# A new whole order, new places of TensorE's unread products, and two weight blocks whose high halves GpSimd copies itself

## Chip, cores and metric

One Trainium2 chip, all 8 of its cores, each on its own two of the 16 graphs. The metric is the device time of the slowest core in microseconds (us). There is no traffic between cores; the weights are read by all.

## What is computed

Each graph has 512 nodes of 256 features and a 512x512 adjacency. Four blocks follow each other; ahead of each the input is layer-normed and rectified, behind each it is added back.

```python
h = relu(layernorm(x)); x = x + L0(h, adj)   # 8 heads of 32: softmax(q k' masked) v, relu, @ Wo
h = relu(layernorm(x)); x = x + L1(h, adj)   # 3 layers: additive attention, layernorm, 256->1024->256 MLP with gelu, layernorm
h = relu(layernorm(x)); x = x + L2(h, adj)   # bilinear attention over one head, elu
h = relu(layernorm(x)); x = x + L3(h, adj)   # additive attention over one head, elu
```

## The kernel before

**Streams and threads.** A core's two graphs are two streams, s = 0 and 1. Everything that an engine does is cut into small steps, and the steps belong to 20 threads (the list `threads`): thread 0 and 1 are the later parts of the two streams (layers L1 to L3, 211 steps each), 2 the score products of L0, 3 their exponentials, 4 the products with the values ("weigh"), 5 the row products, 6 the row maxima, 7 the transposes of the maxima, 8 the sums and the output projection, 9 to 12 the fronts of the streams (query, key, value, masks), 13 the product of the L2 weights, 14 GpSimd's splits of weights, 15 its cast DMAs, 16 an addition of a bias, 17 the self masks, 18 the head stacks that SP brings, 19 SP's loads.

**The order.** `ORDER` is a string of 828 characters, one per step, in base 36: the character names the thread whose next step comes. Every engine's program is woven by the same string (`weave`), and each engine runs its own part strictly in that order; semaphores only hold it back. So the string decides what TensorE, VectorE, ScalarE, GpSimd and SP have in front of them when something is late. `after_tiles` makes GpSimd's cast DMAs and SP's loads wait for as many exponentials as the string has ahead of them.

**TensorE in L0.** Four kinds of product share the head of the program (up to about 144 us). A row product (`rows`, L918) uses 32 rows of the array for one head (32x128 weights); four neighbouring tiles a to a+3 lie in four different groups of 32 rows and write four different banks (`row_tile`, `SB4`). A step of the thread issues two of them; VectorE takes each bank with a maximum (L1678). A score product (`score`, L940 and L946) uses 97 and then 128 rows, the first six tiles 96 rows and small 16-row products. A weigh step (`weigh`, L1009) has four fp32 products side by side in four groups of 32 columns, for the values and again for the ones. All the rest is 128x128: projections, transposes, and later the MLP (`up`, `down`), the attention (`turned`, L1196, and the weigh of the later layers) and the transposes of the normed tiles (`turn(s, u)`, L481).

**Unread products.** `WARM` gives, for places in TensorE's program, a number of 128x512 products whose result nobody reads (`warm`, L464). They stand in the order ahead of the named step and run whether TensorE would have waited there or not. There are 115.

**Weights.** The kernel multiplies fp32 matrices as fp16 high and low halves in three products (`mm3`, L457 to L459). For the L1 blocks (W_UP, W_UP+1, W_UP+2 for the first MLP matrix, W_DOWN and so on for the second) SP loads the fp32 block into a slot (`load_weight`, L639), GpSimd issues a DMA that reads the block again from HBM and casts it into the high half (`cast_block`, L755), and GpSimd's `split` subtracts that half from the fp32 slot into the low half (L762), in pieces of 128x512 for the first three blocks and of 128x256 behind them. `w_lo` counts the pieces. VectorE may write `mask_self` (L577), whose memory is W_UP's slot, only when W_UP is split; SP may load W_UP+1 only when W_DOWN is split; the first `up` waits for W_DOWN too.

```python
def split(blk, c):
    hi, lo, src = piece(blk, c)
    pool.wait_ge(loaded[KIND[blk]], 16 * LOADS_TO[blk])
    pool.wait_ge(cast[KIND[blk]], 16 * CASTS_TO[blk])
    nc.gpsimd.tensor_tensor(lo, src, hi, ALU.subtract).then_inc(w_lo, 1)
```

Of the kernel before, what the change touches and what calls it, by code (L numbers as in the profile page):

```python
# [38 lines left out]
L1N = 3  # L39
# [10 lines left out]
W_L0, W_TAIL, W_UP, W_DOWN = 0, 1, 2, 5  # L50
# [19 lines left out]
WARM = {("rank", 1, 1): 6, ("rank", 1, 2): 3, ("row", 0): 2, ("row", 1): 8, ("row", 13): 2, ("row", 15): 2,  # L70
        ("row", 4): 3, ("row", 9): 2, ("score", 6): 1, ("score", 9): 1, ("turn", 0, 2): 7, ("turn", 0, 9): 1,
        ("turned", 0, 0, 1): 1, ("turned", 0, 1, 0): 3, ("turned", 0, 1, 2): 1, ("turned", 0, 2, 1): 10,
        ("turned", 0, 2, 2): 1, ("turned", 0, 3, 0): 5, ("turned", 0, 4, 1): 1, ("turned", 0, 4, 3): 1,
        ("turned", 1, 1, 0): 3, ("turned", 1, 1, 1): 1, ("turned", 1, 2, 0): 1, ("turned", 1, 2, 1): 1,
        ("turned", 1, 3, 0): 3, ("turned", 1, 4, 3): 2, ("up", 1, 2, 1): 3, ("weigh", 0, 1, 0): 14,
        ("weigh", 0, 1, 1): 1, ("weigh", 0, 1, 2): 3, ("weigh", 0, 2, 0): 7, ("weigh", 0, 2, 1): 12,
        ("weigh", 0, 4, 3): 2, ("weigh", 1, 4, 0): 1}
# [9 lines left out]
ORDER = ("a5b5b5669j66695a6b6c65ac6a665966669665c56aa9fa5773c665225323352c6224656c3223ij52",  # L87
         "bc93532j325i3cc6636666666cc2fcccc7c62c5i67c3c4cc6356cc2236542352526e265336435626",
         "53486262656i834j6f6875666e32378283252528b2333634e25b583663226d3d2ee34j2253656266",
         "6d66364i343e323jd3763jd22782284ed2d2e823338d38j283h423jf2d83h823333332422482022h",  # L90
         "20408342e3h33e2032f24022388228332330330280e8408000404008880088808f00808001011011",
         "0000110g100111e0e10000e010111010gge0e11g10ef1001000100100g000110111e111101111101",
         "1e10e1e1e111e1e1e11111000101010000101e111001010e011011101e101101100100000000e000",
         "100e00000000e01000001001e1011111111g101011g1e101e11111111e1001011110001000101111",
         "00100110011ege11011101011000e000010010000000000000000110000001011111011111011111",
         "11111111001111110101000100000010000101001010011101111100111111111101010000101000",
         "0101101101101001101011111111")


def build(nc, x, adj, Wq, Wk, Wv, Wo, attn_w, attn_b, W1, b1, W2, b2, g1, beta1, g2, beta2,  # L100
          L2W, L2b, L2attn, L3W, L3a, out):
    ctx = ExitStack()
    with ctx:
# [100 lines left out]
        def sem(name):  # L204
            return ctx.enter_context(nc.semaphore(name))
# [5 lines left out]
        cast = {kind: sem(f"cast_{kind}") for kind in ("tail", "up", "down")}  # L211
        l0_hi, l0_lo, w_lo = (sem(n) for n in ("l0_hi", "l0_lo", "w_lo"))
# [53 lines left out]
        KIND = {W_TAIL: "tail"} | {W_UP + l: "up" for l in range(L1N)} | {W_DOWN + l: "down" for l in range(L1N)}  # L266
        LOADS_TO = {W_TAIL: 2} | {blk + l: l + 1 for blk in (W_UP, W_DOWN) for l in range(L1N)}
        CASTS_TO = LOADS_TO | {W_TAIL: 1}
# [59 lines left out]
        cast_steps = 7 * [""]  # L328
# [126 lines left out]
        def tensor_parts(pe, free):  # L455
# [10 lines left out]
            def keep_warm(bank, *place):  # L466

                warm(bank, WARM.get(place, 0))

# [154 lines left out]
        with nc.Block() as block:  # L624
# [127 lines left out]
            def _(pool):  # L752
# [5 lines left out]
                def split(blk, c):  # L758
                    hi, lo, src = piece(blk, c)
                    pool.wait_ge(loaded[KIND[blk]], 16 * LOADS_TO[blk])  # L760
                    pool.wait_ge(cast[KIND[blk]], 16 * CASTS_TO[blk])
                    nc.gpsimd.tensor_tensor(lo, src, hi, ALU.subtract).then_inc(w_lo, 1)  # L762
# [12 lines left out]
                def heads():  # L775
# [53 lines left out]
                    def casts():  # L829
                        early = ((W_TAIL, 2, L3W), (W_UP, 0, W1[0]), (W_DOWN, 0, W2[0]), (W_UP + 1, 0, W1[1]))  # L830
# [10 lines left out]
                        yield  # L841
                        cast_block(W_DOWN + 2, 0, W2[2])
# [1246 lines left out]
```

## Time and profile before

| | us |
|---|---|
| median of 3 runs | 434.19 (433.81 to 434.54) |
| the profiled execution's own time | 433.8 |
| its span on the slowest core (core 5) | 432.1 |
| spans of the 8 cores | 425.5 to 432.1 |
| busy in the span: TensorE, VectorE, ScalarE, GpSimd | 401.1, 307.0, 255.7, 115.1 |

The span runs from the first to the last instruction of the slowest core; 1.7 us of the execution lie outside it. TensorE's busy time counts the latency of a product, so it says where the engine had nothing in flight, not how well it was used; what a product costs in a stream is read from the distance of its start to the next start. PEclk is the clock that TensorE was granted: 1.00 is 2.4 GHz and 0.50 is 1.2 GHz, so a stretch at 0.68 was partly at either.

### The profile page before, as it was taken

The numbers are of one execution on the slowest core, as the hardware profiler recorded it, in microseconds if no ns is written. First come the engines' busy times: TensorE is split into PE (matmuls) and PEld (weight loads), VectorE is DVE, ScalarE is ACT, GpSimd is POOL, SyncE is SP. The second block draws the span as 40 slices with busy tenths as digits, with TensorE's granted clock in tenths as the row PEclk, the third lists the DMA queues.
The fourth block names the chain that finished last, engine by engine and source line by source line (L and its number), as shares of the span: only waits on it lengthen the run. The fifth ranks groups of instructions, "written<-read, shape, count | busy, mean of one in ns | idle before, by whom it ended". The sixth has DMA issues, their size and how long they took to land. (4 is left out here: it accounts for less than half of the span.)

```text
span 432.1 us, 7937 instructions; the slowest of 8 cores (425.5 to 432.1 us)
## 1 busy us (share of the span) xinstructions
PE 401.1 (93%) x2797; PEld 251.5 (58%) x2797; DVE 307.0 (71%) x910; ACT 255.7 (59%) x459; POOL 115.1 (27%) x148
## 2 busy tenths in 40 slices
PE   6999999999999689999899999999999998999785
PEld 6344343345337356756576766757666674767674
DVE  4796658532846964796997678699738559979777
ACT  3244445655586389546767554857655546675785
POOL 5550101330413316731322423024310300221000
PEclk9995999899999779999999999999999999999898
DMA  8673374265823203421000200000000000000002
GB/s 222 163 191 74 99 190 118 33 170 101 149 87 49 49 1 99 49 58 42 2 1 2 80 18 2 0 2 1 3 2 0 2 2 1 2 0 2 2 0 99
DMA packets 22808, 23.38 MB, mean 54 GB/s; under 512 B 7136, under 2 KB 18544, under 8 KB 22512
## 3 DMA queue, kind: packets, MB, share of 16 engines
q1 hardware_dynamic: 18432, 19.57, 16.3%
q0 software_dynamic: 4208, 3.28, 5.8%
q8 instruction: 23, 0.38, 0.4%
q14 instruction: 17, 0.14, 0.1%
q10 hardware_dynamic: 128, 0.02, 0.0%
HBM read 22.96 MB, written 3.15 MB: 60 GB/s over the span
## 5 line engine op out<-in xcount | busy, mean ns | idle before, releaser
L1910 DVE TENSOR_TENSOR arena<-g_full,arena 128x512 f16<-128x512 f32 x48 | 34.1, 717 | 47.1 <-ACT g_full L1560 33.2
L1560 ACT ACTIVATE arena<-U,b_col 128x512 f16<-128x512 f32 x48 | 33.0, 687 | 37.3 <-PE U L459 33.5
L1392 ACT ACTIVATE arena<-U 128x512 f32<-128x512 f32 x64 | 36.2, 598 | 30.0 <-PE U L946 29.9
L457 PE MATMUL Y<-weights_hi,arena 128*128 128x256 f16 x192 | 52.3, 273 | 0.5 <-DVE arena L1910 0.5
L438 POOL TENSOR_TENSOR rstd<-ve,minus_half 128x4 f32<-128x4 f32 x20 | 22.2, 1112 | 114.9 <-DVE mean_neg L591 114.8
L459 PE MATMUL Y<-weights_hi,arena 128*128 128x256 f16 x192 | 52.3, 273 | 0.0
L458 PE MATMUL Y<-weights_lo,arena 128*128 128x256 f16 x192 | 52.3, 273 | 0.0
L457 PE MATMUL U<-hT_hi,weights_hi 128*128 128x512 f16 x112 | 43.7, 390 | 3.5 <-DVE hT_lo L1650 2.2
L457 PE MATMUL G<-arena 128*128 128x256 f16 x160 | 43.7, 273 | 2.5 <-DVE arena L1955 1.5
L458 PE MATMUL G<-arena 128*128 128x256 f16 x160 | 43.6, 273 | 0.0
L459 PE MATMUL G<-arena 128*128 128x256 f16 x160 | 43.6, 273 | 0.0
L458 PE MATMUL U<-hT_lo,weights_hi 128*128 128x512 f16 x112 | 43.5, 388 | 0.0
L459 PE MATMUL U<-hT_hi,weights_lo 128*128 128x512 f16 x112 | 43.5, 388 | 0.0
L762 POOL TENSOR_TENSOR weights_lo<-arena,weights_hi 128x256 f16<-128x256 f32 (+1 forms) x32 | 26.6, 852 | 28.5 <-DMA arena<-in_L_gnn_W 28.5
L1560 ACT ACTIVATE g_full<-U,b_col 128x512 f32<-128x512 f32 x48 | 32.8, 683 | 0.0
L867 POOL TENSOR_TENSOR arena<-arena 128x256 f16<-128x256 f32 x24 | 15.4, 672 | 63.8 <-DVE less_top L1840 63.8
L1196 PE MATMUL P<-ident,probs 128*128 128x128 f32 x160 | 24.3, 282 | 6.3 <-DVE small L1829 3.4
L1857 DVE TENSOR_TENSOR arena<-P,arena 128x512 f16<-128x512 f32 x40 | 27.0, 684 | 3.5 <-ACT arena L1535 3.3
L1196 PEld LDWEIGHTS P<-ident,probs 128*128 128x128 f32 x160 | 19.1, 145 | 12.5 <-DVE arena L1857 5.4
L1535 ACT ACTIVATE arena<-P 128x512 f16<-128x512 f32 x40 | 23.3, 590 | 5.0 <-PE P L1196 4.8
L946 PE MATMUL U<-probs,ident_bf 128*128 128x512 bf16 x64 | 25.7, 402 | 0.0
L755 POOL DMA_DIRECT2D weights_hi<-in_L_gnn_W x7 | 6.1, 867 | 67.3 <-ACT arena L1392 48.7
(292 smaller groups left out, 977.3 us busy)
## 6 DMA issues: line engine op xcount, KB each, us to landing
arena<-in_L_gnn_W SPq DMA_DIRECT2D x5, 1024.0 KB, 5.5
weights_hi<-in_L_gnn_W POOLq DMA_DIRECT2D x6, 512.0 KB, 6.6
qk_parts<-arena SPq DMA_DIRECT2D x8, 256.0 KB, 3.0
arena<-qk_parts SPq DMA_DIRECT2D x12, 128.0 KB, 4.0
z<-in_adj SPq DMA_DIRECT2D x1, 1024.0 KB, 9.3
probs<-in_adj SPq DMA_DIRECT2D x1, 1024.0 KB, 8.5
mask_self<-in_L_gnn_W SPq DMA_DIRECT2D x1, 1024.0 KB, 5.4
out<-x SPq DMA_DIRECT2D x4, 256.0 KB, 2.1
```

What stands on the lines that cost most here:

```text
L438: nc.gpsimd.tensor_tensor(rstd[:, s, :], ve[:, s, :], minus_half[:, :], ALU.pow)\
L457: nc.tensor.matmul(dst, ah, bh, start=start, stop=False, skip_group_check=True)
L458: nc.tensor.matmul(dst, ah, bl, start=False, stop=False, skip_group_check=True)
L459: return nc.tensor.matmul(dst, al, bh, start=False, stop=stop, skip_group_check=True)
L762: nc.gpsimd.tensor_tensor(lo, src, hi, ALU.subtract).then_inc(w_lo, 1)
L946: nc.tensor.matmul(bank[:, :], ident_bf[:, :], MASK_T[s][:, j, :], start=False, stop=True, skip_group_check=True).then_inc(sT_ps, 1)
L1196: last = nc.tensor.transpose(PB[t % 2][:, j * P:j * P + P], PR[:, s, t, j * P:j * P + P], ident[:, :])
L1392: nc.scalar.activation(PT[:, i % (2 * HG), :], U[i % 2][:, :], ACT.Exp, scale=SCALE)\
L1535: nc.scalar.activation(PTH[:, t, :], PB[t % 2][:, :], ACT.Copy).then_inc(pt_hi[s], 1)
L1560: nc.scalar.activation(dst, U[c % 2][:, :], ACT.Gelu, bias=b1_col[:, l, c:c + 1]).then_inc(g_ready[s], 1)
L1857: v.tensor_tensor(PTL[:, i, :], PB[i % 2][:, :], PTH[:, i, :], ALU.subtract)\
L1910: v.tensor_tensor(GL[:, c % RING, :], G32[:, c % 2, :], GH[:, c % RING, :], ALU.subtract)\
```

## The change

The order string is another one of 826 characters, the table of unread products has other places and sums to 135 in place of 115. For the blocks W_UP and W_DOWN GpSimd makes the high half itself, by a `tensor_copy` of each of the eight 128x512 pieces from the fp32 slot ahead of its subtraction, with a semaphore of its own between the two; the two cast DMAs of these blocks and their two steps go. Ahead of the last cast DMA, that of W_DOWN+2, stands a new wait for the one of W_DOWN+1.

```diff
--- before.py
+++ after.py
@@ -67,14 +67,15 @@
 WARM_UP = 14
 WARM_TURN = 5
 RING = 4
-WARM = {("rank", 1, 1): 6, ("rank", 1, 2): 3, ("row", 0): 2, ("row", 1): 8, ("row", 13): 2, ("row", 15): 2,
-        ("row", 4): 3, ("row", 9): 2, ("score", 6): 1, ("score", 9): 1, ("turn", 0, 2): 7, ("turn", 0, 9): 1,
-        ("turned", 0, 0, 1): 1, ("turned", 0, 1, 0): 3, ("turned", 0, 1, 2): 1, ("turned", 0, 2, 1): 10,
-        ("turned", 0, 2, 2): 1, ("turned", 0, 3, 0): 5, ("turned", 0, 4, 1): 1, ("turned", 0, 4, 3): 1,
-        ("turned", 1, 1, 0): 3, ("turned", 1, 1, 1): 1, ("turned", 1, 2, 0): 1, ("turned", 1, 2, 1): 1,
-        ("turned", 1, 3, 0): 3, ("turned", 1, 4, 3): 2, ("up", 1, 2, 1): 3, ("weigh", 0, 1, 0): 14,
-        ("weigh", 0, 1, 1): 1, ("weigh", 0, 1, 2): 3, ("weigh", 0, 2, 0): 7, ("weigh", 0, 2, 1): 12,
-        ("weigh", 0, 4, 3): 2, ("weigh", 1, 4, 0): 1}
+WARM = {("rank", 1, 0): 7, ("rank", 1, 1): 2, ("row", 0): 7, ("row", 10): 1, ("row", 11): 3, ("row", 13): 3,
+        ("row", 2): 1, ("row", 8): 1, ("score", 0): 1, ("score", 8): 1, ("turn", 0, 2): 8, ("turn", 1, 2): 1,
+        ("turn", 1, 8): 1, ("turn", 1, 9): 4, ("turned", 0, 1, 0): 5, ("turned", 0, 1, 3): 7,
+        ("turned", 0, 2, 0): 2, ("turned", 0, 2, 1): 4, ("turned", 0, 2, 2): 10, ("turned", 0, 3, 0): 1,
+        ("turned", 0, 4, 0): 2, ("turned", 1, 0, 0): 2, ("turned", 1, 0, 1): 1, ("turned", 1, 0, 2): 1,
+        ("turned", 1, 1, 1): 1, ("turned", 1, 2, 1): 1, ("turned", 1, 3, 1): 3, ("up", 0, 0, 0): 4,
+        ("up", 0, 0, 1): 5, ("up", 1, 0, 1): 3, ("up", 1, 1, 1): 3, ("up", 1, 2, 0): 4, ("up", 1, 2, 1): 2,
+        ("weigh", 0, 1, 0): 8, ("weigh", 0, 1, 1): 1, ("weigh", 0, 1, 2): 7, ("weigh", 0, 2, 1): 14,
+        ("weigh", 1, 0, 1): 1, ("weigh", 1, 2, 1): 1, ("weigh", 1, 4, 0): 1}
 WA_PARTS = 2 * ND * 2
 CONSTS = 3 + 3 * ND + L1N + 1
 DOTS = 2 * 4
@@ -84,17 +85,17 @@
 
 
 
-ORDER = ("a5b5b5669j66695a6b6c65ac6a665966669665c56aa9fa5773c665225323352c6224656c3223ij52",
-         "bc93532j325i3cc6636666666cc2fcccc7c62c5i67c3c4cc6356cc2236542352526e265336435626",
-         "53486262656i834j6f6875666e32378283252528b2333634e25b583663226d3d2ee34j2253656266",
-         "6d66364i343e323jd3763jd22782284ed2d2e823338d38j283h423jf2d83h823333332422482022h",
-         "20408342e3h33e2032f24022388228332330330280e8408000404008880088808f00808001011011",
-         "0000110g100111e0e10000e010111010gge0e11g10ef1001000100100g000110111e111101111101",
-         "1e10e1e1e111e1e1e11111000101010000101e111001010e011011101e101101100100000000e000",
-         "100e00000000e01000001001e1011111111g101011g1e101e11111111e1001011110001000101111",
-         "00100110011ege11011101011000e000010010000000000000000110000001011111011111011111",
-         "11111111001111110101000100000010000101001010011101111100111111111101010000101000",
-         "0101101101101001101011111111")
+ORDER = ("b6655a965b66669a6c6a59959ab555aa56ja66676c6725653i6936c233225c262c3645c6f62jb336",
+         "623c53232666666e5j654262icc3ccc33cic265236ccc7j7cci6ciccc6666326e62563e542554365",
+         "243e65663625238822565362668332842872855428e25562373233fjjjj3b632366e2b3d46662h32",
+         "d55323e2333364262jdd6462d36377632832248483e3283dh232d22d88d433e8322823338e244220",
+         "23840388223823f2330h0833203243822e23300204084040008h80008f0888800008800101010000",
+         "001101100011111000001111010011fe10101000g00100010e1010111111100e1111ge1110111111",
+         "10011111110010010001011e1100e1010011e01e110e1e11001ee11000g00000001e00ee10eg0000",
+         "00e0e0e00g00e100010001e10e111111e011111110111e101111110101111100001000101e110110",
+         "e010010g11110111001110000000eg10000001000000000001000g00010011111111111011111101",
+         "11111101111011110001001000010100000000011001011111101101111111111000000100100101",
+         "01101011101010101011111111")
 
 
 def build(nc, x, adj, Wq, Wk, Wv, Wo, attn_w, attn_b, W1, b1, W2, b2, g1, beta1, g2, beta2,
@@ -209,7 +210,7 @@
 
         loaded = {kind: sem(f"loaded_{kind}") for kind in ("q", "k", "vo", "l2w", "tail", "up", "down")}
         cast = {kind: sem(f"cast_{kind}") for kind in ("tail", "up", "down")}
-        l0_hi, l0_lo, w_lo = (sem(n) for n in ("l0_hi", "l0_lo", "w_lo"))
+        l0_hi, l0_lo, w_hi, w_lo = (sem(n) for n in ("l0_hi", "l0_lo", "w_hi", "w_lo"))
         query_ps, query_half, query_hi, query_lo = (
             sem(n) for n in ("query_ps", "query_half", "query_hi", "query_lo"))
         const_ready, ident_ready, seed_ready, g2_ready, c_add_done = (
@@ -265,7 +266,8 @@
             SLOT[blk] = arena[:, 2048:4096]
         KIND = {W_TAIL: "tail"} | {W_UP + l: "up" for l in range(L1N)} | {W_DOWN + l: "down" for l in range(L1N)}
         LOADS_TO = {W_TAIL: 2} | {blk + l: l + 1 for blk in (W_UP, W_DOWN) for l in range(L1N)}
-        CASTS_TO = LOADS_TO | {W_TAIL: 1}
+        OWN_CAST = (W_UP, W_DOWN)
+        CASTS_TO = {W_TAIL: 1} | {blk + l: l for blk in OWN_CAST for l in range(1, L1N)}
         HALVED = LATE[1:]
         PIECES = [(W_TAIL, 2)] + [(blk, c) for blk in (W_UP, W_DOWN, W_UP + 1) for c in range(4)] \
             + [(blk, c) for blk in HALVED for c in range(8)]
@@ -325,7 +327,7 @@
             + [c for letter in "ppgg" for c in steps(letter, "", "")] + steps("p", "", "p", "")
         query_steps = steps("p", "", "", "G", "G", "G", "G", "", "")
         split_steps = (len(PIECES) + 1) * [""]
-        cast_steps = 7 * [""]
+        cast_steps = 5 * [""]
         beta_steps = STREAMS * NT * [""]
         copy_steps = STREAMS * steps("", "")
 
@@ -758,7 +760,11 @@
                 def split(blk, c):
                     hi, lo, src = piece(blk, c)
                     pool.wait_ge(loaded[KIND[blk]], 16 * LOADS_TO[blk])
-                    pool.wait_ge(cast[KIND[blk]], 16 * CASTS_TO[blk])
+                    if blk in OWN_CAST:
+                        nc.gpsimd.tensor_copy(hi, src).then_inc(w_hi, 1)
+                        pool.wait_ge(w_hi, OWN_CAST.index(blk) * 4 + c + 1)
+                    else:
+                        pool.wait_ge(cast[KIND[blk]], 16 * CASTS_TO[blk])
                     nc.gpsimd.tensor_tensor(lo, src, hi, ALU.subtract).then_inc(w_lo, 1)
 
                 def lower_front(w):
@@ -827,7 +833,7 @@
                                 yield
 
                     def casts():
-                        early = ((W_TAIL, 2, L3W), (W_UP, 0, W1[0]), (W_DOWN, 0, W2[0]), (W_UP + 1, 0, W1[1]))
+                        early = ((W_TAIL, 2, L3W), (W_UP + 1, 0, W1[1]))
                         for k, block in enumerate(early):
                             after_tiles(pool, CASTS, k)
                             cast_block(*block)
@@ -839,6 +845,7 @@
                         pool.wait_ge(o_lo[1], 2)
                         cast_block(W_UP + 2, 0, W1[2])
                         yield
+                        pool.wait_ge(cast["down"], 16 * CASTS_TO[W_DOWN + 1])
                         cast_block(W_DOWN + 2, 0, W2[2])
                         yield
```

## Rows read from the trace of the kernel before

**Rows 1.** Spans and mean granted TensorE clock of each core

```profile
core 3: 430.8 us, clock 0.975
...
core 5: 432.1 us, clock 0.966
core 6: 426.1 us, clock 0.986
```

**Rows 2.** TensorE of core 5: first and last score product, turn(0,2), turn(1,2)

```profile
30.97 0.39 PE L940 MATMUL U<-arena 96*128 96x512 f16 x1
...
126.70 0.38 PE L940 MATMUL U<-weights_hi,weights_lo 97*128 97x512 f16 x1
...
144.36 1.09 PE L481 MATMUL G<-ident,y 128*128 128x128 f32 x8 [0.85 <-POOL y L449]
...
181.46 1.06 PE L481 MATMUL U<-ident,y 128*128 128x128 f32 x8
```

**Rows 3.** The same four places on core 6

```profile
31.29 0.39 PE L940 MATMUL U<-arena 96*128 96x512 f16 x1
...
120.82 0.38 PE L940 MATMUL U<-weights_hi,weights_lo 97*128 97x512 f16 x1
...
138.48 1.09 PE L481 MATMUL G<-ident,y 128*128 128x128 f32 x8 [0.85 <-POOL y L449]
...
175.56 1.07 PE L481 MATMUL U<-ident,y 128*128 128x128 f32 x8
```

**Rows 4.** Core 5: length; busy PE, PEld, DVE, ACT, POOL; PEclk, DMA share, GB/s

```profile
15.00:36.00 21.00, 20.30 (x118) 8.52 (x119) 19.42 (x62) 8.40 (x14) 8.70 (x8) 0.95 0.74 174
44.00:144.00 100.00, 98.03 (x665) 44.49 (x661) 58.32 (x176) 56.29 (x106) 24.83 (x32) 0.98 0.51 110
144.40:181.50 37.10, 31.72 (x209) 20.83 (x210) 25.56 (x79) 27.49 (x42) 16.16 (x20) 0.86 0.21 43
181.50:402.00 220.50, 208.66 (x1520) 146.66 (x1519) 171.71 (x519) 134.37 (x238) 56.22 (x71) 1.00 0.04 11
```

**Rows 5.** TensorE between scores, a pair of row products and a weigh step

```profile
60.58 0.38 PE L940 MATMUL U<-arena 97*128 97x512 f16 x1
60.79 0.38 PE L946 MATMUL U<-probs,ident_bf 128*128 128x512 bf16 x1
61.10 0.39 PE L918 MATMUL P<-arena 32*128 32x512 f16 x2
61.42 1.06 PE L1009 MATMUL Y<-arena,tT 128*32 128x512 f32 x8
```

**Rows 6.** TensorE where four row products stand side by side

```profile
83.78 0.39 PE L918 MATMUL P<-arena 32*128 32x512 f16 x2
...
84.11 0.39 PE L940 MATMUL U<-arena 97*128 97x512 f16 x1
```

**Rows 7.** VectorE: two of four maxima behind the row products of rows 6

```profile
84.20 0.69 DVE L1678 CUSTOM_DVE_ANT_0 weights_hi<-P,mask 128x512 bf16<-128x512 f32 x1 [4.87 <-PE G L918]
...
84.82 0.69 DVE L1678 CUSTOM_DVE_ANT_0 weights_lo<-P,mask 128x512 bf16<-128x512 f32 x1
```

**Rows 8.** GpSimd: a small cast, one cast DMA, splits of W_UP and W_DOWN

```profile
1.81 0.29 POOL L784 CAST ident_bf<-ident 128x128 bf16<-128x128 f32 x1
...
70.16 0.92 POOL L755 DMA_DIRECT2D weights_hi<-in_L_gnn_W  x1 [16.69 <-ACT arena L1392]
75.33 4.49 POOL L762 TENSOR_TENSOR weights_lo<-mask_self,weights_hi 128x512 f16<-128x512 f32 x4 [4.25 <-DMA mask_self<-in_L_gnn_W]
93.55 3.38 POOL L762 TENSOR_TENSOR weights_lo<-arena,weights_hi 128x512 f16<-128x512 f32 x3 [13.73 <-DMA arena<-in_L_gnn_W]
```

**Rows 9.** VectorE's copy of the first self mask

```profile
103.96 0.69 DVE L577 COPY mask_self<-mask 128x2048 bf16<-128x2048 bf16 x1
```

**Rows 10.** TensorE of core 3: the first score product

```profile
35.19 0.39 PE L940 MATMUL U<-arena 96*128 96x512 f16 x1
```

## The prediction

> **What bounds the kernel now.** The cores were read first [rows 1]: the metric is core 5, 432.1 us, and core 6 needs 426.1 us for the same program. The granted clock goes with it, 0.966 against 0.986. So part of the time is not in the order at all, and the question is where the cores part. The starts of four fixed places tell it [rows 2, 3]. From the first to the last score product core 5 takes 126.70 - 30.97 = 95.7 us and core 6 takes 89.5 us: all of the 6 us between them lie there. From there to turn(0,2) both take 17.7 us, and from turn(0,2) to turn(1,2) both take 37.1 us. The other cores have these two times within 0.2 us as well. In the first stretch TensorE's clock therefore sets the pace, in the last it does not: there core 5 had a granted clock of 0.86 [rows 4] and lost nothing by it.
>
> The busy times by stretch [rows 4] fit. Up to 36 us VectorE is busy 19.4 of 21 us with the masks and the first maxima: it leads and TensorE's row products follow. From 44 to 144 us TensorE is busy 98.0 of 100 us and VectorE 58.3: TensorE is the bound. From 144.4 to 181.5 us TensorE idles 5.4 of 37.1 us while one stream alone waits for norms, gelus and maxima. From 181.5 to 402 us it idles 11.8 of 220.5 us: nearly full, though some of that is unread products.
>
> **What one place in TensorE's queue costs.** The starts of successive products [rows 5]: between two products that use 97 or more rows and 128 columns it is 0.21 us for 512 columns, 0.22 between others of the kind. From such a product to a pair of row products it is 0.31 us, and from the pair, which works for 0.22, to the weigh step 0.32. A change into or out of 32-row or 32-column shape costs 0.09 to 0.10 us above the product itself. I take 0.095. From the pair at 83.78 to the score at 84.11 four row products take 0.33 us [rows 6], as long as the two at 61.10: four that stand side by side cost one product, 0.22 us, not two. An unread product is another 128x512 product: 0.22 us when nothing else is late.
>
> **The order, part by part.** I walked both strings through the list of threads and wrote down TensorE's steps. Counted between the first weigh step and turn(0,2), the TensorE-bound part:
> - Costly changes of shape fall from 62 to 50: 12 x 0.095 = 1.1 us less.
> - The row products 24 to 63 stand in 13 sets in place of 18, since four neighbours now more often stand together: 5 x 0.22 = 1.1 us less.
> - Ahead of the first weigh step 3 more costly changes and one or two sets go. VectorE leads there, so I price them at nothing. That cover gone, they are worth up to 3 x 0.095 + 0.22 = 0.5 us.
>
> The grouped rows need all four banks free, and VectorE takes 0.62 us from one maximum to the next [rows 7]. In 44 to 144 us it idles 41.7 us, so I count no new wait; if the four banks are late at each of the five new sets by a whole maximum, 5 x 0.62 = 3.1 us come back. That is the other end of the bound.
>
> **The unread products.** Ahead of turn(0,2) they go from 29 to 26. Those three are worth 0.7 us if they were late work and nothing if they filled a wait; 19 of the old ones stand ahead of the first score, where VectorE leads, so nothing is taken. Between turn(0,2) and turn(1,2) there were none and there are 22 now: 22 x 0.22 = 4.8 us of work in a stretch where TensorE idles 5.4 us and where its clock mattered nothing. I price them at nothing, with the idle time as their cover. Uncovered they cost 4.8 us. Behind turn(1,2) there are 87 for 86; 0.2 us at most.
>
> **The later order.** Behind turn(1,2) the products are the same and only their sequence differs. Nothing in the trace prices a sequence. The bounds are the waits that it can win, half of the 11.8 us idle there being generous, and the same on the other side. The two strings have the same skeleton (eight pairs of `up` and `down` in turns, stream 1 half a layer behind), so the nearest row is that of the same work in the same way: no change. I widen the range by 1 to 2 us for it.
>
> **GpSimd.** Two cast DMAs go, 0.92 us of its time for the one shown [rows 8] and about as much for the other, and with them 2 MB of reading from HBM. Eight copies of 128x512 come. The nearest rows are the 128x128 cast of 0.29 us, four times which is 1.2 us, and the subtraction of the same piece, 4.49 / 4 = 1.12 us. I take 1.1: 9 us, 7 net. For W_UP the data is there at 75.3 us; copies and subtractions end at 84.4, and the first one who waits for it, VectorE's mask copy, comes at 103.96 [rows 9]. In the new string W_UP's load also stands 6 exponentials earlier, but behind SP's last two stack steps, which wait for the bounce of stream 1, so I count no lead. For W_DOWN three pieces start at 93.55 and end 3.3 us later than now, about 100 us. The last piece ends 1.1 us later, and with it the load of W_UP+1, whose pieces come more than 10 us behind. Nothing queued on GpSimd behind these pieces, a norm's power and its y tile, is due within the 3 us. GpSimd is busy 24.8 of 100 us here [rows 4]. Cost nothing; without the cover 1.1 us. Two added waits, on its own copy and on the cast of W_DOWN+1, are for things long done or its own predecessor. A gain from less DMA traffic: the DMA share is 0.51, and TensorE waits for no transfer in the stretch. Nothing.
>
> **The sum.** 1.1 + 1.1 = 2.2 us less. The profiled execution took 433.8 us, 1.7 of them around the span; 433.8 - 2.2 = 431.6. The median of the runs stands 0.4 above it: 434.2 - 2.2 = 432.0 us.
>
> **If only the sets pay.** A 97-row product follows a 128-row one and is followed by one at 0.21 us, with no surcharge, and only next to 32-row or 32-column products are there 0.095 us [rows 5]. If these 0.095 us were not the change of shape but stood ahead of any such product, sparing changes would win nothing: the sum is the sets' 1.1 us and the time 433.1. The surcharge behind the pair, ahead of a product of another shape, speaks against it; 0.03. The Trainium skill, page TensorE: Matmul & The Clock Gate, in its part 3 on packing small matmuls, says that a weight load overlaps a matmul in flight only when its row group differs; by that, each load that shares rows with its predecessor would be exposed, grouped or not. The trace disagrees for the 128-row products.
>
> **Rivals.**
> (a) More than the sum is won, 0.25. Core 5 is 6.2 us behind core 6 by its clock in the scores. If the new order leaves no low clock there, core 3 becomes the slowest with 430.8 us, since its first score comes at 35.2 us in place of 31.0 [rows 10]. That is 1.3 us more, 430.7. If half of the 5.4 us idle behind turn(0,2) goes too, 434.2 - 2.2 - 1.3 - 2.4 = 428.3. For it: the order there is drawn anew and the grouped rows leave fewer thin places. Against: the six 16-row scores and the weigh steps, next to which core 5's clock fell, are all still there.
> (b) The grouped rows wait for VectorE and give back what they save, 0.14: 434.2 us. Against it are VectorE's 41.7 idle us; for it, that four maxima take 2.5 us.
> (c) Slower, 0.12: the 22 unread products behind turn(0,2). If the new order has real work ready there, they stand ahead of it: 4.8 - 2.2 = 2.6 more, 436.7 us. It decides from 10 of the 22 on the path (10 x 0.22 = 2.2).
> (d) Slower, 0.08: the low clock of core 5's scores meets the late start of core 3, by chance. 430.8 - 2.2 + 6.2 = 434.8 of span, 2.7 above now, 436.9 us.
> That the change doesn't do what it says is in (b): the rows then don't run four at a time.
>
> **How the numbers follow.** The forecast has 0.38, the sets alone 0.03, (a) 0.25: faster by over 0.2% (0.9 us, about what a measurement of this kernel can tell from no change) 0.66. Within it, (b), 0.14. Slower, (c) and (d), 0.20. The range goes from just inside (a)'s end to (c)'s, 428.5 to 436.7; the forecast's own, with 1 us either way for the later order, is 431 to 433.
>
> **What would show it.** Right: from first to last score product some 2 us less on a core whose clock stays at 1.00; sets of four at L918 with 0.33 us to the next start and no gap in them; 37 us or less from turn(0,2) to turn(1,2), with L464 in it and hardly idle; GpSimd's W_UP and W_DOWN pieces done ahead of L577. Wrong: idle time at L918 ended by nmin; the stretch behind turn(0,2) longer than 37.1 us; a low clock between 30 and 80 us on the slowest core; behind turn(1,2) more than 1 us of difference either way, which would say that the sequence itself is worth more than the parts that I can price.

## The result and the profile after

The changed kernel takes 427.63 us (median of 4 runs), the kernel before 434.29 us on the same chip: ratio 0.9841, 95% interval 0.9821 to 0.986. That is 6.7 us less. The sum forecast 2.2, and the range ended at 428.5. One of the four runs took 451.34 us, all cores of one die being slower at a lower clock; the ratio leaves it out.

The cores first, as before [rows 1]: the mean clock is now above 0.99 on all of them, and the slowest is core 3.

```profile
core 2: 422.4 us, clock 0.995
core 3: 424.9 us, clock 0.991
...
core 6: 421.8 us, clock 0.993
```

The four fixed places on TensorE of core 3 in the kernel after, to be read against [rows 2, 3] (L947 is the score product, L483 the transposes of `turn`):

```profile
32.46 0.38 PE L947 MATMUL U<-arena 96*128 96x512 f16 x1 [0.19 <-ACT tops L1422]
...
119.33 0.39 PE L947 MATMUL U<-weights_hi,weights_lo 97*128 97x512 f16 x1
...
137.09 1.09 PE L483 MATMUL G<-ident,y 128*128 128x128 f32 x8 [0.63 <-POOL y L451]
...
174.89 1.04 PE L483 MATMUL U<-ident,y 128*128 128x128 f32 x8
```

From the first to the last score product it is 119.33 - 32.46 = 86.9 us, and it is 86.9 us on all eight cores. Before it was 89.5 on the four cores whose clock held and 91.9 to 95.7 on the others. From there to turn(0,2) it is 17.8 us (17.7), from turn(0,2) to turn(1,2) 37.8 (37.1). The windows of the same core, to be read against [rows 4]:

```profile
15.00:36.00 21.00, 20.22 (x126) 9.08 (x124) 18.92 (x59) 9.01 (x15) 9.59 (x9) 1.00 0.60 175
44.00:140.00 96.00, 93.89 (x660) 43.89 (x659) 57.85 (x179) 56.55 (x107) 28.08 (x39) 1.00 0.48 104
137.20:175.00 37.80, 33.97 (x237) 22.75 (x238) 24.40 (x79) 27.30 (x42) 8.61 (x11) 1.00 0.12 15
```

PEclk is 1.00 in each. In the third TensorE idles 3.8 us in place of 5.4, with the unread products in it, and the stretch is 0.7 us longer all the same.

The four row products of a group do run side by side. On core 5 after, the first group behind a score takes 31.17 - 30.84 = 0.33 us, as the prediction took it:

```profile
30.84 0.39 PE L925 MATMUL G<-arena 32*128 32x512 f16 x2
30.85 0.39 PE L925 MATMUL P<-arena 32*128 32x512 f16 x2
31.17 0.39 PE L947 MATMUL U<-arena 96*128 96x512 f16 x1
```

Not every group does: the one at 41.56 us takes 0.59, its last product waiting for VectorE.

Adding up stretches gives two sums. **A core whose clock held in both kernels**, core 6 before (span 426.1) and core 6 after (421.8), the times of the other cores with a held clock being the same within 0.3 us: first score product 1.6 us earlier on cores with equal first transposes, scores 2.6 shorter, turn(0,2) to turn(1,2) 0.7 longer, the layers behind it (205.1 to 205.4 us before, 204.0 to 204.5 after) 0.9 shorter, the end 0.4 longer: about 4 us less (4.3 on core 6). The 205 us run from turn(1,2) to the last block but one of the transposes of normed tiles. **The slowest core**: core 5 before, core 3 after, 432.1 - 424.9 = 7.2 us less, of which the score stretch is 95.7 - 86.9 = 8.8. The other 6.2 of these 8.8 are the clock that core 5 lost; core 3 gives 1.5 back by its late start, 32.5 in place of 31.0.

**Two falls, not one.** The 6.2 us come from two places. Core 5 ran at 1.2 GHz from 33.8 to 44.1 us, at the first scores, and once more from 78.2 to 81.6 us. The second fall alone costs 1.6 us on core 5 of e3 and core 3 of e1 (scores of 91.1 in place of 89.5 us); so the first costs some 4.6. Core 1 of before had only the second, from 74.1 to 77.5 us, and its scores took 91.9 us:

```profile
74.00:84.00 10.00, 10.00 (x70) 3.92 (x68) 4.17 (x13) 5.81 (x10) 1.10 (x1) 0.83 0.04 7
```

In the profiles of programs with before's head the second fall struck 6 of 24 cores, and it struck one core each of e8 and e9. In the six profiles with the change's head it is on none of 48. No experiment isolates what removed it.

**Where the clock fell.** First core 5 of the kernel before, in its fall at the first score products. Then core 3 of the changed kernel in a second profile of it (e14): the stretch ahead of the fall and the fall itself:

```profile
33.80:44.00 10.20, 10.20 (x46) 3.97 (x45) 5.36 (x11) 3.59 (x6) 0.00 (x0) 0.50 0.28 73
```

```profile
15.00:31.00 16.00, 15.23 (x97) 6.80 (x95) 15.81 (x51) 6.70 (x12) 7.77 (x7) 1.00 0.70 192
31.70:41.90 10.20, 10.20 (x45) 4.17 (x47) 6.44 (x15) 4.56 (x8) 0.96 (x1) 0.50 0.43 76
```

TensorE was busy in all 10.20 us of both falls and yet had 0.50, which is 1.2 GHz. The fall of the changed kernel has 45 products where core 6 of its first profile, with its clock, has 71 in the same time:

```profile
15.00:31.00 16.00, 14.97 (x96) 6.75 (x94) 15.64 (x52) 6.70 (x12) 7.77 (x7) 1.00 0.71 206
31.70:41.90 10.20, 10.14 (x71) 4.06 (x74) 9.06 (x22) 6.59 (x12) 0.96 (x1) 1.00 0.30 65
```

Ahead of the fall the core that fell had been busier (15.23 us of 16) than the one that did not (14.97). So the busy share does not tell which core will fall; that part stays open. The Trainium skill, page TensorE: Matmul & The Clock Gate, in the section Why this matters for your kernels, counts idle gaps between bursts of matmuls as what drops the rate in the middle of a kernel. The trace disagrees here: the only wait of core 5 in the 10 us ahead of its fall is this one, of half a microsecond.

```profile
PE G L918 <- DVE nmin L1678: 0.5, 1, 0.5
```

Idle time ahead is not without weight, though: e17 below idles 1.05 us more of 11.6 us ahead of this place, in waits of at most 0.8 us, and falls on all eight cores.

**The start.** TensorE of core 1 before (L459 the end of a projection, L918 row products, L970 transposes of the maxima, L940 first score), and of core 2 after (L925, L977, L947). Both have their first transposes at 9.2 us:

```profile
29.79 0.27 PE L459 MATMUL U<-weights_hi,hT_lo 128*128 128x256 f16 x1
29.99 0.39 PE L918 MATMUL P<-arena 32*128 32x512 f16 x2
30.31 0.28 PE L970 MATMUL G<-ident,nmin 128*16 128x128 f32 x1
30.52 0.81 PE L918 MATMUL G<-arena 32*128 32x512 f16 x2
31.26 0.39 PE L940 MATMUL U<-arena 96*128 96x512 f16 x1
```

```profile
28.26 0.39 PE L925 MATMUL P<-arena 32*128 32x512 f16 x2
29.06 0.27 PE L977 MATMUL G<-ident,nmin 128*16 128x128 f32 x1 [0.41 <-DVE nmin L1685]
29.17 0.38 PE L466 MATMUL U<-weights_hi 128*128 128x512 f16 x1
29.73 0.38 PE L947 MATMUL U<-arena 96*128 96x512 f16 x1 [0.19 <-ACT tops L1422]
```

VectorE of the same two cores: its waits on row products up to 31 us, and the read of the sixteenth maximum, the last that the transposes need. Before:

```profile
DVE weights_hi L1678 <- PE P L918: 1.1, 2, 0.7
```

```profile
21.60 0.69 DVE L1678 CUSTOM_DVE_ANT_0 weights_hi<-G,mask 128x512 bf16<-128x512 f32 x1 [0.41 <-PE P L918]
...
29.66 0.08 DVE L1678 DVE_READ_ACCUMULATOR2_ANT nmin<- 128x1 f32 x1
```

After, where no wait of VectorE on a row product stands ahead of 31 us:

```profile
28.83 0.08 DVE L1685 DVE_READ_ACCUMULATOR2_ANT nmin<- 128x1 f32 x1
```

The 1.1 us are one wait of 0.41 ahead of the maximum at 21.60 and one of 0.67 that ends at 30.41, behind the sixteenth, so only the first of them delays the transposes. The first maximum starts at 17.2 us in both. Of two maxima in a row the second starts 0.61 us behind the first where nothing is late; in the kernel before four of the sixteen start later than that, each within 0.04 us of the end of its row product: 0.09, 0.14, 0.50 and 0.08 us, 0.81 in all. After the change none does. So the sixteenth comes 0.83 us earlier; the transposes stand 0.15 us behind its end in place of 0.57, since TensorE no longer has a projection in front of them; and the first score stands 0.67 behind the transposes in place of 0.95. 0.83 + 0.42 + 0.28 = 1.53, the whole of 31.26 - 29.73.

**GpSimd** of core 3 after: copy and subtraction of the first and the last piece of W_UP, and of W_DOWN; the row with the mask copy is VectorE's:

```profile
64.27 0.61 POOL L764 CAST weights_hi<-mask_self 128x512 f16<-128x512 f32 x1 [14.26 <-DMA mask_self<-in_L_gnn_W]
64.96 1.16 POOL L768 TENSOR_TENSOR weights_lo<-mask_self,weights_hi 128x512 f16<-128x512 f32 x1
...
70.34 1.16 POOL L768 TENSOR_TENSOR weights_lo<-mask_self,weights_hi 128x512 f16<-128x512 f32 x1
...
84.37 0.60 POOL L764 CAST weights_hi<-arena 128x512 f16<-128x512 f32 x1 [7.73 <-DMA arena<-in_L_gnn_W]
...
91.42 1.16 POOL L768 TENSOR_TENSOR weights_lo<-arena,weights_hi 128x512 f16<-128x512 f32 x1
```

```profile
L579 DVE COPY mask_self<-mask x2: 687/690/693, 77.0 to 113.1; 128x2048 bf16<-128x2048 bf16 x2
```

A copy takes 0.61 us, not 1.1; W_UP is split at 70.34 + 1.16 = 71.5, ahead of its first reader at 77.0, and W_DOWN at 92.6, where about 100 was taken.

### The profile page after: what moved, and what is told of

It reads as the page before. It is cut to its first block and busy times, and to the rows that moved or that the text cites. A ratio compares the mean times of both kernels' runs of the same rounds, so it can differ in the third digit from the quotient of the medians.

```text
span 424.9 us, 7974 instructions; the slowest of 8 cores (421.8 to 424.9 us)
## 1 busy us (share of the span) xinstructions
PE 396.0 (93%) x2817; PEld 252.1 (59%) x2817; DVE 305.9 (72%) x910; ACT 254.5 (60%) x459; POOL 116.5 (27%) x154
## 5 line engine op out<-in xcount | busy, mean ns | idle before, releaser
L440 POOL TENSOR_TENSOR rstd<-ve,minus_half 128x4 f32<-128x4 f32 x20 | 20.9, 1046 | 115.5 <-DVE mean_neg L593 115.3
L459 PE MATMUL Y<-weights_hi,arena 128*128 128x256 f16 x192 | 52.3, 273 | 0.0
L459 PE MATMUL G<-arena 128*128 128x256 f16 x160 | 43.7, 273 | 3.9 <-DVE arena L1962 1.7
L459 PE MATMUL U<-hT_hi,weights_hi 128*128 128x512 f16 x112 | 42.5, 380 | 2.7 <-DVE hT_lo L1657 1.3
L461 PE MATMUL U<-hT_hi,weights_lo 128*128 128x512 f16 x112 | 42.4, 379 | 0.0
L460 PE MATMUL U<-hT_lo,weights_hi 128*128 128x512 f16 x112 | 42.4, 379 | 0.0
L953 PE MATMUL U<-probs,ident_bf 128*128 128x512 bf16 x64 | 24.4, 381 | 0.0
L1533 ACT ACTIVATE probs<-probs,less_top 128x512 f32<-128x512 f32 x32 | 22.9, 717 | 0.0
```

The costliest lines, as they stand in the source:

```text
L459: nc.tensor.matmul(dst, ah, bh, start=start, stop=False, skip_group_check=True)
L460: nc.tensor.matmul(dst, ah, bl, start=False, stop=False, skip_group_check=True)
L461: return nc.tensor.matmul(dst, al, bh, start=False, stop=stop, skip_group_check=True)
L953: nc.tensor.matmul(bank[:, :], ident_bf[:, :], MASK_T[s][:, j, :], start=False, stop=True, skip_group_check=True).then_inc(sT_ps, 1)
L1533: nc.scalar.activation(PR[:, s, t, :], PR[:, s, t, :], ACT.Exp, bias=less_top[:, s, t:t + 1], accum_out=RSUM[:, s, 0, t:t + 1]).then_inc(p ...
```

## The experiments

The experiments ran in four groups, each on one chip together with the kernel before (e1 to e4; e5, e6, e8, e9; e7, e11 to e13; e14 to e17), and each ratio is to the kernel before on that chip. Low clock is counted as cores of the profiled run whose clock falls to 1.2 GHz between 25 and 40 us; "scores" is the first to the last score product on the cores whose clock holds throughout it; where no core's did, the low clock is named beside the figure. The second fall, at 72 to 79 us, is not in the last column.

| label | us | ratio, 95% interval | scores | cores low |
|---|---|---|---|---|
| before | 434.29 | | 89.5 | 3 |
| the change | 427.63 | 0.984 [0.982, 0.986] | 86.9 | 0 |
| e1_copies_alone | 434.3 | 1.003 [0.999, 1.007] | 89.5 | 2 |
| e2_head_of_after | 427.06 | 0.989 [0.982, 0.996] | 86.9 | 0 |
| e3_rest_of_after | 433.7 | 1.001 [0.998, 1.004] | 89.5 | 1 |
| e4_no_fill_after_turn02 | 428.44 | 0.992 [0.988, 0.996] | 86.9 | 0 |
| e5_grouped_rows_only | 440.29 | 1.017 [1.008, 1.026] | 93.7 (low at 59.5) | 7 |
| e6_after_ungrouped | 432.35 | 0.999 [0.996, 1.002] | 89.1 | 4 |
| e7_filled_first_scores | 431.26 | 0.996 [0.994, 0.998] | 90.6 | 0 |
| e8_after_to_first_score | 433.15 | 1.002 [0.998, 1.005] | 89.5 | 4 |
| e9_after_to_first_weigh | 429.9 | 0.994 [0.990, 0.999] | 89.5 | 0 |
| e11_first_group_into_before | 434.41 | 1.004 [1.001, 1.007] | 89.9 | 2 |
| e12_first_group_undone | 430.77 | 0.994 [0.991, 0.997] | 87.3 | 3 |
| e13_longer_warm_up | 426.6 | 0.989 [0.984, 0.994] | 86.9 | 1 |
| e14_change_again | 427.44 | 0.986 [0.982, 0.991] | 86.9 | 2 |
| e15_two_sure_scores | 426.82 | 0.987 [0.982, 0.993] | 87.5 | 0 |
| e16_before_in_the_middle | 427.08 | 0.987 [0.979, 0.995] | 86.9 | 1 |
| e17_fewer_early_products | 431.64 | 0.996 [0.993, 1.000] | 86.9 (low at 26.0, 3.4 us) | 8 |

In the diffs BEFORE is the order string of before without its two steps `f`, which the dropped cast DMAs leave over, and AFTER that of the change. The unread products go with their part of the order. All kernels have GpSimd's own copies.

### Which part carries the gain

```diff
 e1_copies_alone
-ORDER = AFTER
+ORDER = BEFORE
-WARM = (the change's)
+WARM = (before's)
```

> GpSimd's copies with the order and the unread products of before (only the two steps of the dropped cast DMAs are taken out of the string). If the order makes the gain (theory H): the time of before, 434.2 us, first to last score product 89.5 us on a core whose clock stays up and 92 to 96 us on some that lose it. If less DMA traffic or an earlier W_UP makes it (theory G): 428 to 431 us, with the first score earlier or the scores' 89.5 us shorter. If the low clock of before was a matter of the chip's moment (theory C): no core loses its clock in the scores in this run either, and the slowest core has 430.8 or less.

No gain. The copies and the 2 MB less of reading are worth nothing, as priced. The low clock is still there: cores 2 and 5 need 95.7 us for the scores. The slowest core and the fastest:

```profile
core 5: 432.6 us, clock 0.966
...
core 7: 425.7 us, clock 0.986
```

```diff
 e2_head_of_after, cut at turn(0,2)
-ORDER = AFTER
+ORDER = AFTER[:394] + BEFORE[394:]
 e3_rest_of_after
-ORDER = AFTER
+ORDER = BEFORE[:394] + AFTER[394:]
```

> The change's order and unread products up to turn(0,2), those of before behind it. H: nearly all of the gain is here: 427 to 428.5 us, 86.9 us from first to last score on all cores, no low clock in it. The later order (theory L, that the new order behind turn(0,2) wins as well): 429.5 us or more. From turn(0,2) to turn(1,2) 37.1 us as before, by H.

> The order and unread products of before up to turn(0,2), the change's behind it. H: 434 us, low clocks in the scores on some cores as before, 37.8 us from turn(0,2) to turn(1,2). L: 432 us or less.

The head alone has the whole gain, 86.9 us on all eight cores; the rest alone has none. In the rest, 0.7 us lost between turn(0,2) and turn(1,2) stand against some 0.9 won behind it.

```diff
 e4_no_fill_after_turn02: the places between turn(0,2) and turn(1,2)
-WARM = {("rank", 1, 0): 7, ..., ("turn", 1, 2): 1, ("turned", 1, 0, 0): 2, ("turned", 1, 0, 1): 1,
-        ("turned", 1, 0, 2): 1, ("up", 0, 0, 0): 4, ("up", 0, 0, 1): 5, ("weigh", 1, 0, 1): 1, ...}
```

> The change without its 22 unread products between turn(0,2) and turn(1,2); nothing that is read is left out. If they stand wholly in waits: the same 427.6 us and the same 37.8 us for the stretch, at a lower clock. If part of them is ahead of real work: the stretch falls to 37.1 us or below and the whole by 0.5 to 1 us. If they keep up a clock that matters there: the stretch gets longer by 1 us or more.

Without these 22 products the stretch is not shorter than 37.8 but 38.0 to 39.3 us. Core 1 of that kernel, the stretch and the next:

```profile
134.40:173.80 39.40, 33.34 (x216) 21.85 (x217) 24.35 (x79) 27.39 (x42) 8.70 (x11) 0.87 0.14 16
173.80:378.00 204.20, 196.21 (x1394) 136.07 (x1393) 158.22 (x476) 123.44 (x215) 60.89 (x77) 1.00 0.06 17
```

The clock is 0.87 and the stretch takes 39.3 us, 1.5 more than in the change, where core 5 of before had 0.86 [rows 4] and lost nothing. So in the new order the clock counts in this stretch, and the unread products hold it at 1.00. That it is the order shows in e16, next: with before's order here the clock falls within this stretch on all eight cores, for 3.4 or 6.8 us, and it takes 37.1 us all the same (37.3 on one).

```diff
 e16_before_in_the_middle: before's order from turn(0,2) to turn(1,2), the change's behind it, no unread products between
-ORDER = AFTER
+ORDER = AFTER[:394] + (before's steps up to turn(1,2)) + (the change's behind it)
```

> The change with the order and the lack of unread products of before between turn(0,2) and turn(1,2), where before took 37.1 and the change 37.8 us. If the stretches are independent: 0.7 us less on every core, fastest core 420.8 us, with the later stretch at 204.2 us. If the change's later order needs its own middle: 205 us there and no gain.

The stretch is 37.1 us again, as before; behind it 204.4 to 204.8 us in place of 204.0 to 204.5 give half of that back. A quiet core gains 0.4 us at most, which the median doesn't resolve: not told apart from the change.

### Grouped row products

```diff
 e6_after_ungrouped: five of the new groups, rows 18 to 21, 28 to 31, 34 to 37, 48 to 51, 52 to 55; the first of them
-...6c6725653i6936c233225c26...
+...6c672563i6936c2533225c26...
```

> The change with five of its groups of four undone, by putting the second pair behind the next score or weigh step: 5 sets and 7 costly changes more. S: 86.9 + 5 x 0.22 + 7 x 0.095 = 88.7 us from first to last score, 429.4 us in all if the clock stays up. If the grouping keeps the clock up: low clocks between 30 and 80 us come back on some cores, 3 to 6 us more on them, 432 us or more. W: the stretch stays at 87 us.

```diff
 e12_first_group_undone: the same edit, that of rows 18 to 21 alone
-...6c6725653i6936c233225c26...
+...6c672563i6936c2533225c26...
```

> The change with only its group 18-21 undone: 20-21 goes behind the second score product. B: low clocks at 30 to 34 us come back on some cores and cost them 4 to 6 us, 430 to 433 us; on the others first to last score is 87.3 us, 0.4 more than the change (one set, two costly changes). If the group is not what keeps the clock: 427.6 to 428 us and no core with a low clock in the scores.

By the prediction's prices e6 has 5 sets and 7 costly changes more, 5 x 0.22 + 7 x 0.095 = 1.8 us: measured 2.2 on the four cores whose clock held. e12 has one set and two changes more, 0.22 + 0.19 = 0.4: measured 0.4. So undoing groups in the new order bears the sum's prices out. But the other cores lose 4.4 us more by their clock. Core 2 of e12 ahead of the fall and in it:

```profile
15.00:31.00 16.00, 15.41 (x94) 7.11 (x93) 15.12 (x47) 7.23 (x11) 9.11 (x8) 1.00 0.65 182
33.90:44.10 10.20, 10.20 (x45) 4.18 (x48) 6.12 (x13) 4.56 (x8) 0.96 (x1) 0.50 0.33 70
```

```diff
 e5_grouped_rows_only: before with six groups pulled together; the first of them, rows 18 to 21, ahead of the first score
-...5773c665225323352c...
+...5773c665522323352c...
 e11_first_group_into_before: before with rows 18 to 21 together behind the first score
-...5773c665225323352c...
+...5773c662552323352c...
```

> The order and unread products of before (with GpSimd's copies), and only six of the row steps pulled up next to the one ahead, so that the row products 18-21, 28-31, 34-37, 38-41, 48-51 and 52-55 go four at a time: 11 costly changes of shape and 6 sets fewer than before. Theory S (the sum of the prediction): first to last score 89.5 - 11 x 0.095 - 6 x 0.22 = 87.1 us where the clock stays up. If the grouping is also what keeps the clock up: no core with a low clock between 30 and 80 us and 430 us or less. If the low clock comes from elsewhere (the first scores): some cores still lose 3 to 6 us, and the whole is 431 to 432 us. Rival W: rows wait for VectorE's maxima, 88.5 us or more.

> The order and unread products of before (with the copies), and only the row products 18-21 put together behind the first score product, as the change has them (before: 18-19 ahead of it, 20-21 behind the second). Theory B (the low clock of the first scores comes from how thinly TensorE works there, and this group thickens it): no low clock between 30 and 45 us; that at 72 to 79 us may stay on a core or two, worth 1.7 us; 430 us or less. If the group is not enough: low clocks at 33 us on some cores as before, 432 to 434 us.

e5 is 1.7% slower. TensorE of core 1, the group ahead of the first score:

```profile
31.02 0.39 PE L917 MATMUL P<-arena 32*128 32x512 f16 x1
32.28 0.38 PE L917 MATMUL P<-arena 32*128 32x512 f16 x1 [0.87 <-DVE nmin L1677]
32.59 0.39 PE L939 MATMUL U<-arena 96*128 96x512 f16 x1
```

This is rival (b)'s wait: where VectorE has no lead to give, the fourth product of a group waits 0.87 us for its bank. The first score comes 1.3 us later (32.59), and seven cores lose their clock for up to 13.7 us. Behind the first score the waits go on. Core 1 has the shortest scores of the eight, 93.7 us, where the sum's prices give 87.1, and one fall of 3.4 us is not enough to account for that. Its longest wait for VectorE is in front of a projection:

```profile
PE P L451 <- DVE nmin L1677: 1.9, 1, 1.9
```

So the prices hold only where the banks are free, and in the old order with six groups they are not.

Core 0 of e5, 30 to 46 us, PEclk 0.59:

```profile
30.00:46.00 16.00, 15.09 (x65) 5.83 (x67) 9.03 (x21) 5.89 (x11) 0.00 (x0) 0.59 0.34 73
```

e11 avoids the wait, and gains nothing either: 89.9 us, 0.4 more than before although the prices have no set more in it, and two cores fall. Grouping alone is not what keeps the clock.

### What keeps the clock at the first scores

```diff
 e8_after_to_first_score and e9_after_to_first_weigh: the change up to the first score, or up to the first weigh step
-ORDER = AFTER
+ORDER = AFTER[:44] + (before's steps, in its order, that are left)
+ORDER = AFTER[:68] + (before's steps, in its order, that are left)
```

> The change's order and unread products only up to the first score product, those of before behind it (with the copies). The start gain alone: first score at 29.7 us in place of 31.3 on a core with the same first transposes, and 89.5 us of scores. If the low clock comes from what stands ahead of the scores (theory A, rows and their unread products): it is gone, 427.5 to 429 us. If it comes from the thin products between the first score and the first weigh step (theory B): still low clocks at 33 us and at 76 us, 431 to 433 us.

> The same with the cut at the first weigh step, so that the change's first six scores with two sets of rows among them (before: three sets) are in it. B: no low clock at 33 us any more; the one at 76 us may stay, since its place is of before: 429 to 431 us. A: as the kernel cut at the first score. Scores 89.1 us by the sum, one set and two costly changes fewer.

Both win the start (first score from 28.9 us), both have before's 89.5 us for the scores. e8 still loses its clock at the first scores on four cores, e9 on none (its core 7 falls at 72.4 us, for 1.6). So what keeps it there lies at least in part between the first score and the first weigh step.

```diff
 e7_filled_first_scores
-ORDER = AFTER
+ORDER = BEFORE
-WARM = (the change's)
+WARM = (before's) | {("score", t): 1 for t in range(6)}
```

> The order of before (with the copies), with one more unread product ahead of each of the first six score products, six in all. B in its general form, that any full-size work there keeps the clock: no low clock between 30 and 45 us, first to last score 89.5 + up to 6 x 0.22 = 90.8 us, 431 us or less in the whole. If only fewer row sets do it: low clocks as before and 434 us or more.

Six unread products, one ahead of each 16-row score, make the kernel before 0.4% faster: the scores take 90.6 us in place of 89.5 (six products at 0.22 are 1.3), and no core falls. Core 5, 30 to 46 us, which in the kernel before had 0.68:

```profile
30.00:46.00 16.00, 15.96 (x99) 5.90 (x98) 12.79 (x34) 8.06 (x15) 0.02 (x1) 1.00 0.47 100
```

```diff
 e17_fewer_early_products
-        ("row", 10): 1, ("row", 11): 3, ("row", 13): 3, ("score", 0): 1
```

> The change without its unread products ahead of the row products 10, 11 and 13 and ahead of the first score, eight in all; the group of four rows stays. If these products keep the clock up at the first scores: low clocks at 30 to 45 us on several cores, 430 us or more. If the group of four does it: no low clock there and 427 to 428 us, or 0.2 us less for the one ahead of the score. The scores' length without a low clock stays 86.9 us.

The change without eight of its unread products ahead of the first score: the clock falls on all eight cores. Core 3, 15 us on and 26.6 us on, and below it core 6 of the change:

```profile
15.00:26.60 11.60, 10.38 (x64) 4.58 (x62) 11.56 (x36) 6.00 (x9) 6.41 (x6) 1.00 0.70 200
26.60:40.30 13.70, 12.55 (x65) 5.61 (x65) 10.25 (x29) 4.40 (x9) 2.34 (x3) 0.70 0.38 109
```

```profile
15.00:26.60 11.60, 11.43 (x70) 4.83 (x67) 11.56 (x38) 5.46 (x9) 6.94 (x7) 1.00 0.77 217
26.60:40.30 13.70, 12.79 (x91) 5.79 (x93) 12.44 (x34) 6.88 (x13) 1.79 (x2) 1.00 0.44 117
```

VectorE is busy 11.56 of 11.60 us either way, so the unread products cost nothing where they stand; they fill 1.05 us of TensorE's idle time, and without them the slowest core is 4 us later. Together with e8, which has these products and falls all the same, this says that the steps ahead of the first score and those behind it are both needed.

```diff
 e13_longer_warm_up
-WARM_UP = 14
+WARM_UP = 26
-WARM_TURN = 5
+WARM_TURN = 9
 e15_two_sure_scores (e14_change_again has no edit)
+        ("score", 1): 1, ("score", 3): 1, ("score", 5): 1
```

> The change with 26 small unread products in place of 14 ahead of the first transposes and 9 in place of 5 behind them. The slowest core of the change has a low clock from 11.2 us and its first score at 32.5 in place of 29.7 us. If the idle time ahead of the first transposes lets the clock fall there: no low clock before 30 us on any core, slowest core 422.5 to 423 us, 425.5 us in all. If the late start comes from the loads instead: no change of the slowest core. If the added products are in the way: all cores 0.5 us or more later at the first score.

> The change itself, for comparison on the same chip: 427 to 427.8 us, fastest core 421.2 to 422 us, slowest 424 to 426 us, 86.9 us from first to last score on all or nearly all cores.

> The change with one more unread product ahead of each of the score products 1, 3 and 5. If low clocks in the first scores still strike a core of the change now and then: the slowest core at most 425 to 426 us in every run, the fastest up by 0.4 to 0.7 us, the median 0 to 1 us below the change's. If the change never loses its clock there: 0.4 to 0.7 us slower than the change.

e14 is the change itself: in ten runs the slowest core took 422.7 to 429.3 us, in four of them with two or three cores at 426.3 to 429.3, nine of 80 in all. So the change is not safe from the fall, it only meets it on fewer cores. The larger number of runs agrees: over 91 runs of the kernel before, made beside the experiments, the fastest core took 425.6 us in the median and the slowest 431.8; over these ten runs 421.2 and 425.7. So the fastest core wins 4.4 us, and the slowest 1.7 more than that. e15 pays 0.6 us on every core for three more products and its slowest core stays within 424.6 to 426.4 in all four runs; its median is inside the change's interval. e13 ends the low clock at 10 us, but all its first scores come at 30.5 to 31.7, and it is not told apart from the change either.

Counting cores of profiled runs: before's head (before, e1, e3) fell on 6 of 24, the change's whole head (the change, e2, e4, e13, e14, e16) on 4 of 48; with one group undone 3 of 8, with five 4 of 8, with fewer early products 8 of 8. These are falls at the first scores, one profile of eight cores to a kernel, so that 3 and 4 of 8 are not told apart.

## Why the prediction was off, step by step

**The sum's terms** for the change of shape and the sets: right in mechanism and nearly in size. Forecast 2.2 us, measured 2.6 on every core whose clock held, and e12 and e6 reproduce the two prices one group at a time (0.4 for 0.4, 2.2 for 1.8). "If only the sets pay" is out with it: e12's one set alone would be 0.22, and e6's five 1.1. e5 shows where the prices end: with VectorE late the groups cost more than they save.

**"Ahead of the first weigh step ... VectorE leads there, so I price them at nothing"**: this step failed. It rested on 19.4 busy us of 21 [rows 4]. The other 1.6 us were not looked at; 1.1 of them were VectorE waiting for row products, 0.41 of that on the way to the first score, which with the shorter hold-ups delayed it by 0.81. The bound given, 0.5 us, priced only shapes and sets, not these waits nor a projection in front of the transposes. Measured 1.6 us, shown by the two traces and by e8 and e9, whose first scores come as early.

**The clock**: the term that was mis-sized most. It stood in rival (a) with 0.25, and the text read it rightly (6.2 us in core 5's scores), but against it stood that "the six 16-row scores and the weigh steps ... are all still there". They are, and the clock held all the same: fewer and fuller row sets and unread products changed the odds (e7, e12, e17), if not by grouping alone (e11). And the price, 430.7, took core 3's 35.2 us [rows 10] as its first score in the new order too; it was 32.5. The miss is 6.7 - 2.2 = 4.5 us: 1.6 by the start, 0.4 by the sum's terms, and by subtraction some 2.5 by the slowest core, that is by the clock and, against it, late starts; over the larger number of runs above it is 1.7. Two of the prediction's sums are also slightly off: half of the 5.4 us idle is 2.7 and not 2.4, which puts (a)'s end at 428.0, and (c) is 434.2 + 2.6 = 436.8. The result lies outside with either.

**Unread products behind turn(0,2)**: they cost nothing, as priced, but not for the reason given. Rival (c) is out, since e4 without them is not faster; the stretch is then 0.2 to 1.5 us longer. "Where its clock mattered nothing" held for the old order only.

**The later order**: forecast no change; measured +0.7 (one of the prediction's signs of being wrong), -0.9 and +0.4 us in three stretches, so that nothing is left. It was right in the sum and not in its parts.

**GpSimd**: right (e1), with a copy at 0.61 us where 1.1 was taken. **Rival (b)** did not happen in the change, yet e5 shows its mechanism. **Rival (d)**, low clock and late start on one core, wasn't seen in the change's two profiles; e11 has it on core 7 (first score at 34.7, scores 96.0 us), with a span of 436.1.

## What to carry to other kernels

On several cores, split the time of the slowest core at a few fixed places before anything is priced: where the same program takes 89.5 us on one core and 95.7 on another, that difference is the largest term, and an edit is to be judged by what it does to it. An engine that is "nearly always busy" leads only if its own waits say so: read what ends them. An unread product that costs nothing where it stands can be worth microseconds behind it, and taking it away can cost more than the time that it takes.

## What was not expected of the hardware

TensorE's clock fell to 1.2 GHz for 10.2 us while the engine was busy all the time, 10.20 of 10.20 us, where 16-row, 32-row and 96-row products stand among the 128-row ones; six more products of 128x512 there prevented it (e7). Why it falls is not shown: these runs vary what TensorE does, and see only how many cores fall. Of two cores with the same program, the one busier ahead of this place fell and the other did not (15.23 and 14.97 us of 16), so what picks the core stays open. The place is nearly fixed, however: in the ten falls of programs with before's or the change's head it began 1.9 to 3.0 us behind the first score product, whether that came at 29.8 or at 34.9 us. That a kernel keeps 2.4 GHz at such a place in one run is no proof: the change did so on all cores in its first profile and on six of eight in its second.
